# Three samples in work at once, two stages each, in a six-stage transformer kernel

## What was changed

Three samples are in work in a step: A and B of one (`a`), C and D of the one before (`c`), E and F of the one before that (`e`). The banks are split two, three and three. Steps are now `a`, `ac`, fourteen times `ace`, `ce`, `e`. `TURNS` is a new table, with a letter for the part beside each count (its rows are left out here). Samples are handed on between parts through SBUF copies. E's normed context is no longer made in B and handed on: the context is loaded a second time, and normed at the start of E from B's statistics. Stages work in smaller pieces where they had more banks: A in six half-units for three, B's scores and E's scores through one bank each, C's products through one.

```diff
-        ps = [ctx.enter_context(nc.psum_tensor(f"ps{u}", [P, 4, BANK], F32)) for u in LANES]
-        pa, pd = ps
+        banks = ctx.enter_context(nc.psum_tensor("ps", [P, 8, BANK], F32))
+        pa, pc, pf = banks[:, 0:2, :], banks[:, 2:5, :], banks[:, 5:8, :]
...
-        Xc = sb("Xc", [P, TT, P])
+        handed = [sb(f"handed{u}", [P, TT, P]) for u in range(2)]
...
-        AREA = 15760
+        AREAS = (9900, 11200, 10680)
...
         def b_scores_tensor(pe, k, g):
-            if g == 0:
-                pe.wait_ge(*at(f"{k}.qk"))
-            if 2 <= g < MP:
-                pe.wait_ge(*at(f"{k}.att{2 * g - 3}"))
+            pe.wait_ge(*at(f"{k}.att{2 * g - 1}" if g else f"{k}.qk"))
             for m in range(2 * g, min(2 * g + 2, MT)):
-                o = pe.matmul(pa[0:rows(m), g % 2, S * (m % 2):S * (m % 2) + S], z.pT[:, P * m:P * m + rows(m)], z.qk, start=True, stop=True)
+                o = pe.matmul(pa[0:rows(m), 0, S * (m % 2):S * (m % 2) + S], z.pT[:, P * m:P * m + rows(m)], z.qk, start=True, stop=True)
...
-        PARTS = [(0, 2 * BANK), (2 * BANK, KV)]
+        E_PARTS = [(a0, min(a0 + BANK, KV)) for a0 in range(0, KV, BANK)]
+        EP = len(E_PARTS)
...
         def e_scores(pe, n, part):
-            if part:
-                pe.wait_ge(*at(f"E.max{n}.0"))
-            elif n:
-                pe.wait_ge(*at(f"E.max{n - 1}"))
-            lo, hi = PARTS[part]
-            for j, a0 in enumerate(range(lo, hi, BANK)):
-                k = min(BANK, hi - a0)
-                m = pe.matmul(pd[:, j, 0:k], SE.q[:, h, P * i:P * i + P], kvT[1][:, a0:a0 + k], start=True, stop=True)
-            m.then_inc(*done("tensor", f"E.s_p{n}.{part}"))
+            k = EP * n + part
+            if k:
+                pe.wait_ge(*at(f"E.max{k - 1}"))
+            lo, hi = E_PARTS[part]
+            pe.matmul(pf[:, 0, 0:hi - lo], SE.q[:, h, P * i:P * i + P], kvT[0][:, lo:hi], start=True, stop=True)\
+                .then_inc(*done("tensor", f"E.s_p{k}"))
...
+        def e_pool(g):
+            z = SE
+            yield
+            g.wait_ge(s_ectx, 32)
+            g.wait_ge(*at("E.stats"))
+            mark(g, "pool", g.tensor_tensor(z.xn, z.xn, over(stats[2][:, 0, :].unsqueeze(2), [P, MT, P]), ALU.subtract), "E.xn0")
+            g.wait_ge(*at("E.xn0"))
+            mark(g, "pool", g.tensor_tensor(z.xn, z.xn, over(stats[2][:, 1, :].unsqueeze(2), [P, MT, P]), ALU.mult), "E.xn")
...
+        STEPS = ("a", "ac", "ace", "ce", "e")
+        FULL = B - 2
+        def step_tensor(pe, names):
+            marks.begin()
+            weave(TURNS["tensor"], **of(names, e=ef_tensor(pe), c=cd_tensor(pe), a=ab_tensor(pe)))
...
-            marks.begin()
-            weave((), first_tensor(pe))
-            end_step(pe, "tensor")
-            with pe.Fori(0, B - 1):
-                marks.begin()
-                weave(TURNS["tensor"], first_tensor(pe), second_tensor(pe))
-                end_step(pe, "tensor")
-            marks.begin()
-            weave((), second_tensor(pe))
+            for names in STEPS:
+                if names == "ace":
+                    with pe.Fori(0, FULL):
+                        step_tensor(pe, names)
+                        end_step(pe, "tensor")
+                else:
+                    step_tensor(pe, names)
+                    if names != STEPS[-1]:
+                        end_step(pe, "tensor")
```

More of the change, by code:

```diff
@@ L14 @@
 P = 128
-LANES = (0, 1)
+PARTS = (0, 1, 2)
 TT = S // P
@@ L24, with weave @@
 TURNS = {
-    "tensor": (
[4 rows of a table removed]
-    "vector": (
[4 rows of a table removed]
-    "scalar": (
[4 rows of a table removed]
-    "pool": (
-        2, 8, 1, 1, 23),
-}
[L45 to L51, removed]
+    "tensor":
[8 rows of a table added]
+    "vector":
[7 rows of a table added]
+    "scalar":
[5 rows of a table added]
+    "pool":
+        "e2 c4 a2 c2 a1 c1 a1 c1 a1 c1 a2 c14",
+}
+def weave(turns, **parts):
+    for turn in turns.split():
+        if turn[0] in parts:
+            for _ in range(int(turn[1:])):
+                next(parts[turn[0]], None)
+    for part in parts.values():
+        for _ in part:
             pass
@@ L358, in a_tensor @@
                 pe.wait_ge(*at(f"A.pT{o}"))
[L359 to L367, removed]
+                for h in range(AH // 2):
+                    m = pe.matmul(pa[0:qn, 0, 9 * h:9 * h + 9], z.pT[0:kn, h, 0:qn], z.v[0:kn, t, AH // 2 * f + h, :], start=True, stop=True)
+                if f:
+                    pe.matmul(pa[0:qn, 0, 72:104], z.qT[:, qs:qs + qn], a_gates[:, :], start=True, stop=True)
+                    m = pe.matmul(pa[0:qn, 0, 104:232], z.remT[0:64, qs:qs + qn], a_ro[:, :], start=True, stop=True)
+                m.then_inc(*done("tensor", f"A.o_p{o}"))
+                if t >= 1 and f == 0:
+                    yield
+                    a_turned(pe, t - 1)
+            yield
+            a_turned(pe, len(QT) - 1)
             yield
@@ L376, in a_maxima, with a_heads @@
+        def a_heads(v, t):
             z = SA
             qs, qn, ks, kn = QT[t]
[L378 to L383, removed]
@@ L444, in a_vector @@
             v.wait_ge(*at("A.remT_p"))
-            step(v, "vector", v.tensor_copy(z.remT[0:64, 0:P], pa[0:64, 1, 0:P]), "A.remT0")
-            step(v, "vector", v.tensor_copy(z.remT[0:64, P:S], pa[64:P, 1, 0:P]), "A.remT")
-            for t in range(1, len(QT) + 1):
-                if t < len(QT):
+            mark(v, "vector", v.tensor_copy(z.remT[0:64, 0:P], pa[0:64, 1, 0:P]), "A.remT0")
+            mark(v, "vector", v.tensor_copy(z.remT[0:64, P:S], pa[64:P, 1, 0:P]), "A.remT")
+            for u in range(1, A_UNITS + 1):
+                if u < A_UNITS:
                     yield
-                    a_maxima(v, t)
-                if t == 1:
+                    a_maxima(v, u)
+                if u == 1:
                     yield
                     b_statistics(v)
-                o = t - 1
-                yield
-                a_heads(v, o)
-                qs, qn, ks, kn = QT[o]
-                yield
-                v.wait_ge(*at(f"A.oT_p{o}"))
-                mark(v, "vector", v.tensor_copy(z.oT[:, qs:qs + qn], pa[:, 1, 0:qn]), f"A.oT{o}")
+                o = u - 1
+                t, f = o // 2, o % 2
+                if t >= 1 and f == 0:
+                    yield
+                    a_turned_vector(v, t - 1)
+                if f:
+                    yield
+                    a_heads(v, t)
             yield
-            b_normed(v)
+            a_turned_vector(v, len(QT) - 1)
+            yield
+            b_normed(v, ahead)
             yield
@@ L648, in b_products_tensor @@
+            o.then_inc(*done("tensor", f"{k}.s_p{g}"))
         def b_products_tensor(pe, k, g):
             z = SB
-            if g == MP + 1:
-                pe.wait_ge(*at(f"{k}.att{MT - 1}"))
+            pe.wait_ge(*at(f"{k}.pw{g}"))
+            for m in range(2 * g, min(2 * g + 2, MT)):
                 for j in range(2):
-                    pe.matmul(pa[:, j, 0:S], b_hhT[:, P * j:P * j + P], z.sl, start=True, stop=False)
-            if g >= 2:
-                pe.wait_ge(*at(f"{k}.pw{g - 2}"))
@@ L657, in b_products_tensor @@
-            for m in range(max(2 * g - 4, 0), min(2 * g - 2, MT)):
-                for j in range(2):
-                    o = pe.matmul(pa[:, 2 + j, 0:P + 1], z.att[0:rows(m), m, P * j:P * j + P], z.pw[0:rows(m), m, :],
-                                  start=m == 0, stop=m == MT - 1)
-            if g == MP + 1:
-                o.then_inc(*done("tensor", f"{k}.u_p"))
+                    o = pe.matmul(pa[:, 1, S * j:S * j + P + 1], z.att[0:rows(m), m % B_RING, P * j:P * j + P], z.pw[0:rows(m), m % B_RING, :],
+                                  start=m == 0 and j == 0, stop=m == MT - 1 and j == 1)
@@ L664, in b_tensor @@
+            o.then_inc(*done("tensor", f"{k}.u_p{g}"))
         def b_tensor(pe):
             z = SB
-            yield
-            pe.wait_ge(*at("B.p"))
-            pe.wait_ge(*at("A.res"))
-            for m in range(MT):
-                o = pe.transpose(pa[:, m // 4, P * (m % 4):P * (m % 4) + rows(m)], z.p[0:rows(m), m, 0:P], ident[0:rows(m), 0:rows(m)])
-            o.then_inc(*done("tensor", "B.pT_p"))
+            for part, tiles in enumerate((range(0, 8), range(8, MT))):
+                yield
+                if part == 0:
+                    pe.wait_ge(*at("B.p0"))
+                    pe.wait_ge(*at("A.res"))
+                else:
+                    pe.wait_ge(*at("B.pTa"))
+                for m in tiles:
+                    o = pe.transpose(pa[:, m // 4 % 2, P * (m % 4):P * (m % 4) + rows(m)], z.p[0:rows(m), m, 0:P], ident[0:rows(m), 0:rows(m)])
+                o.then_inc(*done("tensor", f"B.pT_p{part}"))
@@ L681, in b_tensor @@
                 for g in range(MP + 2):
-                    yield
-                    b_scores_tensor(pe, k, g) if g < MP else None
-                    yield
```

(145 more changed lines are left out.)

972 lines of the change are left out of this document (487 added, 485 removed), and 32 rows, old and new, of the table TURNS.

## What the kernel has to compute

```
x = LN(x + L0_attn(x))              # A: 16 heads, local window, and 64 latents
x = LN(x + L0_xattn(x, ctx_1024))   # B: 3 rounds of slot attention over 1601 rows, GRU
x = LN(x + L0_ffn(x))               # C: 16 heads, values and outputs picked from 8 experts
x = LN(x + L1_attn(x))              # D: selective scan, 256 channels x 16 states
x = LN(x + L1_xattn(ctx_1024, x, mask))  # E: 8 heads, 256 rows over 1601 + 256 keys
x = LN(x + L1_ffn(x))               # F: top-1 of 8 experts
```

## Baseline

| what | value |
|---|---|
| time, median of 3 runs (lowest to highest) | 6638.39 us (6631.17 to 6641.06) |
| the profiled execution: its own time, its span | 6634.69 us, 6632.9 us |
| TensorE matmul busy | 5419.2 us (82%), 30,880 instructions |
| VectorE busy | 4547.2 us (69%), 8,411 instructions |
| ScalarE busy | 2856.4 us (43%), 6,354 instructions |
| GpSimd busy | 1473.6 us (22%), 464 instructions |
| mean granted TensorE clock | 0.874 |
| chain of waits | TensorE 55%, VectorE 29%, issue 7%, ScalarE 7% of the span |

### Its profile

The page is one execution under the profiler, slowest core; times in us unless marked ns, Lnnn a source line. Parts: engine busy times, 40 slices in busy tenths (PEclk is TensorE's granted clock), DMA queues, the critical chain, the costliest instruction groups (busy, mean ns, idle before and its releaser), DMA issues.

```text
span 6632.9 us, 82364 instructions
## 1 busy us (share of the span) xinstructions
PE 5419.2 (82%) x30880; PEld 4083.3 (62%) x30880; DVE 4547.2 (69%) x8411; ACT 2856.4 (43%) x6354; POOL 1473.6 (22%) x464
## 2 busy tenths in 40 slices
PE   4659788796978969788796978969789697987958
PEld 3537567474765747567474765747567475765736
DVE  3576767667677776767767677676767767676663
ACT  1425344352534525344352534525345353444524
POOL 2131213213122222213213122221213212032120
PEclk6779799797988979899897988979889797988979
DMA  1000000000000000000000000000000000000000
GB/s 36 1 12 1 14 1 1 14 1 14 1 14 1 1 14 1 14 1 1 14 1 14 1 14 1 1 14 1 14 1 1 14 1 14 1 1 14 1 7 2
DMA packets 52986, 45.05 MB, mean 7 GB/s; under 512 B 7099, under 2 KB 50069, under 8 KB 52501
## 3 DMA queue, kind: packets, MB, share of 16 engines
q1 hardware_dynamic: 52500, 38.76, 1.9%
HBM read 23.54 MB, written 2.10 MB: 4 GB/s over the span
## 4 chain that ended last, share of the span: by engine, by line
PE 55%; DVE 29%; issue 7%; ACT 7%; POOL 1%; DMA 1%; POOLq 1%; SPq 0%; DVEq 0%; ACTq 0%
PE ps L1562 9%; PE ps L1549 8%; PE ps L659 4%; PE ps L1540 4%; PE ps L644 4%; DVE area L1096 3%; DVE area L1394 3%; PE ps L1032 3%; PE ps L1339 3%; DVE area L1650 2%; DVE area L1079 2%; PE ps L1796 2%; PE ps L995 2%; DVE area L382 1%; PE ps L1020 1%
## 5 line engine op out<-in xcount | busy, mean ns | idle before, releaser
L1549 PE MATMUL ps<-area 128*128 128x128 f32 (+1 forms) x7680 | 1038.9, 277 | 5.1 <-DVE area L1689 3.7
L1549 PEld LDWEIGHTS ps<-area 128*128 128x128 f32 (+1 forms) x7680 | 954.4, 192 | 80.0 <-issue 58.3
L1562 PE MATMUL ps<-kvT,area 128*128 128x512 f32 (+1 forms) x2048 | 912.9, 569 | 71.3 <-DVE area L1650 70.3
L1737 ACT ACTIVATE area<-ps 128x512 f32<-128x512 f32 (+1 forms) x1024 | 582.8, 569 | 750.5 <-PE ps L1540 748.1
L1650 DVE CUSTOM_DVE_ANT_0 area<-ps,area 128x1024 f32<-128x1024 f32 (+1 forms) x512 | 589.4, 1151 | 446.3 <-PE ps L1562 401.5
L1210 POOL TENSOR_TENSOR area<-area 128x2048 f32<-128x2048 f32 x128 | 462.9, 3622 | 1920.6 <-DVE area L1123 1695.4
L1540 PE MATMUL ps<-ident,area 128*128 128x128 f32 (+1 forms) x3840 | 601.6, 277 | 37.5 <-ACT area L1730 27.1
L1223 POOL TENSOR_TENSOR area<-area 128x2048 f32<-128x2048 f32 x96 | 418.3, 4364 | 948.7 <-DVE area L1144 826.1
L1562 PEld LDWEIGHTS ps<-kvT,area 128*128 128x128 f32 x2048 | 354.9, 191 | 359.1 <-issue 254.0
L1540 PEld LDWEIGHTS ps<-ident,area 128*128 128x128 f32 (+1 forms) x3840 | 439.9, 142 | 111.5 <-ACT area L1730 30.9
L1079 DVE TENSOR_REDUCE area<-area 128x256 f32<-128x2048 f32 x128 | 477.6, 3742 | 42.7 <-POOL area L1210 42.7
(11 more groups left out here) (367 smaller groups left out, 9418.5 us busy)
## 6 DMA issues: line engine op xcount, KB each, us to landing
kvT<-kvT SPq DMA_DIRECT2D x16, 800.5 KB, 7.2
area<-in_ctx SPq DMA_DIRECT2D x16, 768.0 KB
e_mask<-in_mask_BxS_bf SPq DMA_DIRECT2D x16, 200.1 KB, 7.1
X<-in_x SPq DMA_DIRECT2D x16, 128.0 KB, 3.1
out<-X SPq DMA_DIRECT2D x16, 128.0 KB, 1.8
area<-in_ctx SPq DMA_DIRECT2D x16, 32.5 KB
kvT<-in_L_ffn_Wq SPq DMA_DIRECT2D x1, 512.0 KB
kvT<-in_L_ffn_Wk SPq DMA_DIRECT2D x1, 512.0 KB
```

The costliest lines, as they stand in the source:

```text
L1549: m = pe.matmul(pd[:, 3, 0:P], SE.pT[0:erows(t), t, :], SE.kv[0:erows(t), t, :], start=t == 0, stop=t == ET - 1)
L1562: m = pe.matmul(pd[:, j, 0:k], SE.q[:, h, P * i:P * i + P], kvT[1][:, a0:a0 + k], start=True, stop=True)
L1737: mark(a, "scalar", a.activation(z.pT[:, t[0]:t[0] + len(t), :], pd[:, 2, 0:P * len(t)].rearrange("p (t q) -> p t q", t=len(t)), ACT.Copy) ...
```

## A guess before measuring

It took two dependent chains, with no engine full, to bound the old kernel; three would fill TensorE nine tenths. Setup and partial steps of 975 us plus 14 x 358 = 5,012 gave 5,987; predicted 5,980 us, range 5,740 to 6,300.

## On the chip

The kernel now needs 3.0% less time.

The kernel takes 6439.25 us (median of 4 runs, 6432.06 to 6444.57) against 6634.83 us before: a ratio of 0.9704, 95% interval 0.9687 to 0.972. It is 3.0% faster; 9.9% had been forecast (5,980 us), and the time lies above the forecast range, which ended at 6,300 us. The profiled execution took 6438.4 us, with a span of 6436.6 us and a mean granted clock of 0.904 (before: 0.874).

What follows compares the result with a forecast made beforehand.

Steps and rivals of the forecast that it cites:

- break-even step of 404 us: Full step of the loop: the length at which the changed kernel would take as long as the one before.
- The filling of idle time: Full step: two dependent chains leave TensorE idle 65 us; with three shorter chains it would be nine tenths full.
- A somewhat higher clock: Full step: TensorE busy 325 to 335 us, for 334.5 before, at a clock somewhat above 0.88.
- Partial steps: Both ends of the loop: A-B alone 200 us, two steps with two chains 260 each, E-F alone 195.
- 15 to 30 us: Serial turns through single score banks lengthen a chain by this much, but the other two chains can fill it.
- forecast 358 us: Length of each of 14 full steps, from TensorE busy 325 to 335 us and nine tenths full; 5,012 us together.
- nine tenths full: Full step: the share of its length in which TensorE would be busy with three chains in work.
- the sum, 5,987: Whole kernel: 975 us for setup and four partial steps, plus 14 full steps of 358 us, 5,012.
- other chains would fill the gaps: Full step: three nearly equal chains, 195, 199 and 185 us, each far shorter than the engines' work, fill one another's waits.
- E's split maxima: VectorE in E: maxima split into four of at most 512 columns, 1,151 ns becoming two of perhaps 0.67; 6 us a sample.

## Afterwards

### Why the prediction was right in its direction and wrong in its size

**The main cause of the measured outcome.** With A and B of one sample, C and D of the one before and E and F of a third in work at once, the loop's full steps got shorter, 376.3 us for 399.8, and there are 14 for 15: 728 us less. Of that, 530 us were lost again at the two ends, where four steps with one or two chains (1,106 us together) stand in place of two (576 us). Both numbers are read from the two traces, and their difference, 198 us, is the gain of 196 us between the spans. By engine, 165 us of it are TensorE's busy time, 5,254 us for 5,419, for as many matmuls (30,880) at a granted clock of 0.904 for 0.874. TensorE's idle time fell only from 1,214 to 1,182 us.

**Direction: right.** Two chains had left TensorE idle 65 us a step, a third one does shorten the step, and the break-even step of 404 us was never near. But the way there was only in part the one forecast. The filling of idle time, on which the forecast rested (65 us a step down to some 28), gave 7.5 us of the 23.5 that a step lost; 16 came from TensorE's busy time, 319 us for 335 at a clock of 0.93 for 0.88. A somewhat higher clock had been forecast, but less than 10 us a step for it.

**Partial steps: 191 us of the miss, the larger error for its size.** They were forecast at 200, 260, 260 and 195 us, 915 together, and took 1,106: 191 us more. The chains had been taken as A-B 195, C-D 199 and E-F 185 us, with "15 to 30 us" for smaller buffers. Run one after another in steps of their own, they took 222, 252 and 227 us: 27, 53 and 42 more. C alone has 44 of C-D's 53: where it had two buffers for the products of values and experts it has one, and GpSimd and VectorE wait 3.7 us for each other at every turn, which is at most 30 of the 44 us. B took 94 us before and takes 121 with one bank for its scores; E's sixteen score rounds take 155 us for 125 with one bank, and E's own load and norm are 14 us (with the two left out, E-F alone took 215 us for 229). No run gave a bank back, so what the banks cost by themselves is argued from these lengths. The forecast had seen the banks and passed over the areas of SBUF, which shrank as well. The order of issue, made for three parts and used in the pair steps with one left out, has a share: with an order of their own these two steps took 25 and 12 us less, the kernel 44 us. The rest of their length stayed, and no run shows its cause; VectorE was then busy 226 and TensorE 210 of 305 us in the pair of A-B and C-D.

**Full step: forecast 358 us, measured 376.3, which makes 257 us over 14 steps.** The sum was loose to begin with: 325 to 335 us of TensorE at nine tenths full make 361 to 372 us, and 358 us asks for 91 to 94%. TensorE's busy time was forecast too high (measured 319), so the failing step is "nine tenths full": it was 85%. Either error alone would have left the sum inside the range that ended at 6,300 us; together they are 448 of the 452 us between the sum, 5,987, and 6,439. The 57 us of idle TensorE in a step of 375.4 have two places. 31 us lie in the first and the last 23.5 us, where the step has just begun or is running out; nothing of this stood in the sum, though a step of the kernel before had 8 and 11 us of idle TensorE in the same places. With E's second load of the context and its norm left out, a full step took 367.1 us: 9 us are the price of the part of the change that makes E's input anew in each step. The prediction had put it at nothing. The other 26 us lie between, 13 of them in three stretches where VectorE has 22 to 23 of 23.5 us.

**That other chains would fill the gaps: partly wrong.** For most of the stretch between the two ends they did. At the start they did not, and the one attempt failed. With pieces of A-B and C-D put ahead of E's waiting fills (the transposes of its context), TensorE was busy 12.8 us in the first 23.5 us, for 6.5, but the kernel took 0.6% longer (ratio 0.9758 for 0.9704). That order also brought E's first fill 6.5 us and A's first transposes 12.6 us later than before, so it stays open whether another could use the wait.

**Doses do not add up.** With half of B's weighted sums left out (10 us of TensorE by lengths, 5.6 of its busy time) a full step stayed where it was in the profile (375.6 for 376.3 us) and the kernel took 0.5% longer. 9 us taken from E's own matmuls gave 1.5 us a step, and 8 us of VectorE in B, on top of the half of B's sums, gave 2.6 in the profile and 4 to 5 by the kernels' times. Four overlapped turns in C gave nothing that can be told from noise (6,436 for 6,439 us). Two executions of the very same full steps differ by 1.1 us in their mean, and in five kernels, with or without such a dose, 47 of 65 full steps took 375.0 to 376.0 us. What holds them there is not known, and no run tested it. So inside a full step no one chain and no one engine was found that sets its length; that the path passes from chain to chain, so that each relief ends at the next one, is a guess that fits these runs and is not shown. Which part holds most of the inner 26 us stays open. Whether a newly searched order for the whole full step would shorten it was not tried.

**VectorE.** It was forecast to get 6 us a sample for E's split maxima; these cost 6.7 us (697 us for 589 over 16 samples). A full step's VectorE time rose from 283 to 295 us. Not foreseen was that B would come to lie beside C's products on GpSimd: B's scaling of the context tiles takes 21.7 us a full step, for 8.6 before.

### What to carry to other kernels

Count a deeper pipeline in two parts: the gain per full step times their number, and the steps that fill and empty it, each at the length that its chains have with the smaller buffers. Measure those lengths by running each chain once alone. And look at what one step boundary costs with all engines waiting: three chains filled the middle of a step here, not its ends, and of the 14 us that a load and a norm added at its very start 9 were paid in every step. Before a small dose is read from a mean step, look how far that mean moves when nothing is changed (1.1 us here). A schedule found for three parts cost 37 of 657 us in the two steps with two parts, against one made for them.

### What the runs showed of the hardware that had not been expected

**VectorE operations stretched beside GpSimd.** The same scaling on VectorE (128x258 in 18 of the 21 a step, both inputs in SBUF) summed over one full step, before and after:

```profile
1135.00:1533.00 398.00, 8.58 (x21) 0.88 0.02 6
```

```profile
1361.00:1737.00 376.00, 21.68 (x21) 0.93 0.03 7
```

Run in A-B's step alone, the new kernel takes 8.57 us for the same 21. One of the long ones in the timeline, and the GpSimd pair beside it:

```profile
1551.72 2.38 DVE L852 TENSOR_TENSOR area<-area 128x258 f32<-128x258 f32 x1
...
1559.06 0.43 DVE L852 TENSOR_TENSOR area<-area 128x258 f32<-128x258 f32 x1
```

```profile
1548.03 9.62 POOL L1266 TENSOR_TENSOR area<-area 128x2048 f32<-128x2048 f32 x2 [33.16 <-DVE area L1187]
```

The operation that falls into the GpSimd pair takes 2.38 us, the one at 1559.06, after the pair has ended, 0.43 us. The Trainium skill, "SBUF — State Buffer", section "Who interferes with whom", says that a VectorE instruction with two SBUF inputs contends with a GpSimd instruction that reads SBUF. By that rule the scaling is held up when it overlaps the products, and the trace agrees, with 21.7 us for 8.6.

**Less TensorE work, lower clock, longer step.** With 36 of B's 78 products left out, A-B alone took 228 us at a granted clock of 0.61; with all of them 220 us at 0.66. TensorE's busy time hardly moved (137.2 us for 135.4), as more of the matmuls ran at the lower of its two levels (1.2 and 2.4 GHz): B's score matmuls, all of them in place, took 643 ns in the mean for 554, and the products that were left 378 ns for 300. It is no accident of one execution: from the load of x to the next A-B alone took 228 us here, and 229 us with VectorE's part for these tiles left out as well, but 221 to 223 us in the seven runs with B's matmuls whole. The Trainium skill, "TensorE: Matmul & The Clock Gate", section "What's actually happening", says that the throttled clock is the default and activity releases the throttle. By that rule less work can cost clock, and this pair of steps agrees. In one full step of each kernel, at a clock of 0.93 in both, TensorE was busy 312 us for 318 and the step stayed as long (376.0 and 375.4 us).
